# Two stores of gathered rows go to ScalarE's queue, all loads of pairs to SyncE's, and one load of layer 1's weights comes later

**Trace summary.** How to read it: one execution, slowest core, us unless ns; L and a number is a source line. 1 busy time by engine, 2 the same in 40 slices (tenths; PEclk the granted TensorE clock), 3 DMA queues, 4 the chain that set the end, 5 groups by cost and what they waited for, 6 DMA issues and landing times.

```text
span 395.4 us, 5901 instructions; the slowest of 8 cores (393.3 to 395.4 us)
## 1 busy us (share of the span) xinstructions
PE 350.5 (89%) x2363; PEld 346.2 (88%) x2363; DVE 342.6 (87%) x234; ACT 217.8 (55%) x510; POOL 29.8 (8%) x29
## 2 busy tenths in 40 slices
PE   0046599988999999999999999999999999999992
PEld 0045599987999999999999999999999999999992
DVE  1255699999999999999999999999999999999820
ACT  1133456573647474748374656576576767475720
POOL 4778000000000000000000000000000000000000
PEclk9999599999999999999999999999999999999996
DMA  6394879997749775776758283998566463720000
GB/s 188 68 247 114 234 235 257 283 262 181 183 117 215 199 181 168 194 191 159 194 145 225 64 234 97 233 213 202 142 137 183 96 190 87 225 53 0 2 0 0
DMA packets 24099, 63.20 MB, mean 160 GB/s; under 512 B 7415, under 2 KB 12955, under 8 KB 23969
## 3 DMA queue, kind: packets, MB, share of 16 engines
q1 hardware_dynamic: 20079, 57.49, 56.3%
q10 hardware_dynamic: 3226, 5.03, 4.2%
q0 software_dynamic: 768, 0.32, 0.9%
HBM read 60.66 MB, written 2.17 MB: 159 GB/s over the span
## 4 chain that ended last, share of the span: by engine, by line
PE 73%; DMA 11%; DVE 6%; SPq 3%; POOL 2%; issue 2%; ACT 0%; ACTq 0%
PE mix L677 70%; DMA x_rows<-gathered 6%; DMA hidden<-hidden_rows 3%; DVE z_lo L607 3%; POOL gathered L428 2%; DVE z L593 2%; PE mix L692 2%; DMA gathered<-table,table_rows 1%; SPq L287 1%; DVE w_split L560 1%; SPq L295 1%; DMA all_ids<-ids 1%; SPq L316 1%; PE mix L699 0%; DVE mixed L601 0%
## 5 line engine op out<-in xcount | busy, mean ns | idle before, releaser
L677 PE MATMUL mix<-w_split,z_hi 126*128 126x400 f32 (+2 forms) x1104 | 223.4, 352 | 26.7 <-ACT z_hi L450 26.5
L677 PEld LDWEIGHTS mix<-w_split,z_hi 126*128 126x128 f32 (+2 forms) x1104 | 198.8, 191 | 27.2 <-issue 25.6
L450 ACT ACTIVATE z_hi<-z 126x1792 fp32r<-126x1792 f32 (+5 forms) x91 | 136.8, 1503 | 114.0 <-DVE z L593 114.0
L607 DVE TENSOR_TENSOR z_lo<-z,z_hi 126x1792 fp32r<-126x1792 f32 (+5 forms) x91 | 160.7, 1767 | 0.3 <-ACT z_hi L450 0.3
L593 DVE TENSOR_TENSOR z<-fields,hidden 126x1792 f32<-126x1792 f32 (+3 forms) x81 | 144.5, 1783 | 6.5 <-PE mix L677 5.3
L677 PEld LDWEIGHTS mix<-w_split,z_lo 126*128 126x128 f32 (+2 forms) x1104 | 137.5, 193 | 13.9 <-DVE z_lo L607 13.8
L677 PE MATMUL mix<-w_split,z_lo 126*128 126x200 f32 (+2 forms) x1104 | 139.2, 276 | 10.4 <-DVE z_lo L607 10.4
L495 ACT ACTIVATE mix<-mix,bias 100x32 f32<-100x32 f32 x176 | 45.1, 258 | 0.0
L495 ACT ACTIVATION_READ_ACCUMULATOR mix<-mix,bias 100x1 f32 x176 | 36.3, 206 | 0.0
L457 ACT ACTIVATE copied<-mix 128x400 f32<-128x400 f32 x24 | 12.1, 505 | 40.7 <-PE mix L677 28.6
L593 DVE TENSOR_TENSOR z<-pairs,x_own 117x1792 f32<-117x1792 f32 (+2 forms) x10 | 16.4, 1647 | 18.7 <-DMA pairs<-x_rows 18.7
(11 more groups left out here) (23 smaller groups left out, 17.6 us busy)
## 6 DMA issues: line engine op xcount, KB each, us to landing
fields<-x_rows SPq DMA_DIRECT2D x16, 882.0 KB
fields<-x_rows SPq DMA_DIRECT2D x16, 756.0 KB
fields<-x_rows SPq DMA_DIRECT2D x16, 640.0 KB, 12.9
pairs<-x_rows SPq DMA_DIRECT2D x6, 819.0 KB
hidden<-hidden_rows SPq DMA_DIRECT2D x16, 252.0 KB
w_raw<-w SPq DMA_DIRECT2D x3, 700.0 KB, 15.3
hidden<-hidden_rows SPq DMA_DIRECT2D x16, 128.0 KB, 10.9
w_raw<-w SPq DMA_DIRECT2D x3, 600.0 KB, 14.2
```

The lines of the kernel that those rows point to most:

```text
L450: act.activation(z_hi[k % Z_SLOTS][area(k)], z[k % Z_SLOTS][area(k)], ACT.Copy).then_inc(hi_made, 1)
L607: dve.tensor_tensor(z_lo[k % Z_SLOTS][area(k)], z[k % Z_SLOTS][area(k)], z_hi[k % Z_SLOTS][area(k)].bitcast(F32), ALU.subtract).then_inc(l ...
L677: mm = pe.matmul(place[:, b, 0:len(halves) * MIX], part[k % Z_SLOTS][rows, i, P * b:P * (b + 1)], w[layer][rows, halves[0]:halves[-1] + 1, ...
```

**Old kernel.**

| what | value |
|---|---|
| median of 3 runs | 398.08 us |
| the profiled execution | 397.19 us |
| its span (slowest core; all cores 393.3 to 395.4) | 395.4 us |
| TensorE busy | 350.5 us (89%) |
| VectorE busy | 342.6 us (87%) |
| ScalarE busy | 217.8 us (55%) |
| DMA moved | 63.20 MB, mean 160 GB/s |
| chain that ended last: TensorE, DMA, VectorE | 73%, 11%, 6% |

**Task.**

```python
e = jnp.stack([tbl_0[ids[:, 0]], ..., tbl_38[ids[:, 38]]], axis=1)      # (512, 39, 32)
hidden = x = e
for i in range(3):
    z = jnp.einsum('bmd,bnd->bmnd', x, hidden).reshape(B, -1, D)
    cur = jnp.einsum('bcd,co->bod', z, Ws[i]) + bs[i][None, :, None]
    cur = jax.nn.relu(cur)
    if i != 2:
        hidden, direct = (cur[:, :100, :], cur[:, 100:, :])
    else:
        direct = cur
    finals.append(direct)
result = jnp.sum(jnp.concatenate(finals, axis=1), axis=-1)
h = jnp.maximum(jnp.concatenate([result, dense_ctx], axis=1) @ W_top1 + b_top1, 0.0)
h = jnp.maximum(h @ W_top2 + b_top2, 0.0)
y = h @ W_top3
```

**Modification.** All loads of pairs are issued by SyncE, in order of the chunks; chunk 0's was issued by ScalarE. The stores of chunks 2 and 3 are issued by ScalarE: chunk 2's behind the splits at the beginning, chunk 3's behind the second `z_hi`. The second piece of layer 1's weights (600 KB) is loaded by SyncE behind chunk 4's store and split behind pass 3; before, ScalarE issued it behind chunk 0's pairs. The first piece is split on both engines ahead of the first product. Pass 1 is one unit where it was two, and its `z_lo` comes ahead of the next product.

```diff
-HALVED = (0, 1, LAST)
+HALVED = (0, LAST)
...
-EARLY_PIECES = 2
-LO_FIRST = (END_UNIT[0] - 1,)
-SPLIT_BEHIND = {FIRST_UNIT[PASS_OF[1, 0]] - 1 + n: FIRST_PIECE[1] + n for n in range(EARLY_PIECES, LAYER_PIECES)}
-SPLIT_BEHIND |= {1 + n: FIRST_PIECE[1] + n for n in range(EARLY_PIECES)}
+EARLY_PIECES = 1
+LO_FIRST = (END_UNIT[0] - 1, END_UNIT[1] - 1)
+SPLIT_BEHIND = {FIRST_UNIT[PASS_OF[1, 0]] - 1 + n: FIRST_PIECE[1] + n for n in range(EARLY_PIECES + 1, LAYER_PIECES)}
+SPLIT_BEHIND |= {END_UNIT[3] - 1: FIRST_PIECE[1] + EARLY_PIECES}
...
@@ block.sync (store_x is moved out of it and takes the engine)
-            store_x(0)
-            store_x(1)
-            load_pairs(sp, 1)
-            store_x(2)
-            for c in range(2, CHUNKS):
+            store_x(sp, 0)
+            store_x(sp, 1)
+            for c in range(4):
+                load_pairs(sp, c)
+            store_x(sp, 4)
+            load_raw(sp, FIRST_PIECE[1] + EARLY_PIECES)
+            for c in range(4, CHUNKS):
                 if c + 1 < CHUNKS:
-                    store_x(c + 1)
+                    store_x(sp, c + 1)
                 load_pairs(sp, c)
...
@@ block.scalar
-            load_raw(act, FIRST_PIECE[1])
+            for n in range(EARLY_PIECES):
+                load_raw(act, FIRST_PIECE[1] + n)
             for n in range(W0_PIECES):
                 split_hi(n)
-            load_pairs(act, 0)
-            for n in range(1, EARLY_PIECES):
-                load_raw(act, FIRST_PIECE[1] + n)
+            for n in range(EARLY_PIECES):
+                split_hi(FIRST_PIECE[1] + n)
+            store_x(act, 2)
             for k in range(len(UNITS)):
                 make_hi(k)
+                if k == END_UNIT[0] - 1:
+                    store_x(act, 3)
...
@@ block.vector
             for n in range(W0_PIECES):
                 fold(n)
                 split_lo(n)
+            for n in range(EARLY_PIECES):
+                split_lo(FIRST_PIECE[1] + n)
             make_products(0)
             for k in range(len(UNITS)):
                 if k in LO_FIRST:
                     make_lo(k)
-                    split_lo(SPLIT_BEHIND[k])
+                    if k in SPLIT_BEHIND:
+                        split_lo(SPLIT_BEHIND[k])
```

More of the change, by code:

```diff
@@ L279, in load_mirror, with store_x, store @@
                              ).then_inc(mirror_loaded[n], 16)
+        def store_x(engine, c):
+            def store(first, count, row):
+                rows = x_rows[c, row:row + count * GATHER_FIELDS, :].rearrange("f (b d) -> (f b) d", d=DIM)
+                engine.dma_start(rows.rearrange("(q r) d -> r q d", r=GATHER),
+                             gathered[0:GATHER, c, first:first + count]).then_inc(x_stored[c], 16)
+            if c > 0:
+                engine.wait_ge(gathered_chunk[c], 16 * GATHERS)
+                store(0, GATHERS, 0)
+                store(0, REPEATED_GATHERS, FIELDS)
+                return
+            for q in range(GATHERS):
+                engine.wait_ge(gathered_first[q], 16)
+                if q < REPEATED_GATHERS:
+                    first = x_rows[c, q * GATHER_FIELDS, :]
+                    rows = bass.AP(tensor=first.tensor, offset=first.offset,
+                                   ap=[[DIM, GATHER], [FIELDS * CHUNK, 2], [1, DIM]])
+                    engine.dma_start(rows, gathered[0:GATHER, c, q:q + 1].to_broadcast([GATHER, 2, DIM])
+                                 ).then_inc(x_stored[c], 16)
+                else:
+                    store(q, 1, q * GATHER_FIELDS)
         def load_pairs(engine, c):
@@ L310, in _ @@
         def _(sp):
[L311 to L334, removed]
             def load_hidden(g, grid, part):
```

**Outcome.** Change in run time: +0.73%.

The changed kernel takes 401.22 us (median of 6 runs, 399.93 to 402.27) where the kernel before takes 398.06 us in 6 runs on the same chip: a ratio of the means of 1.0073, with a 95% interval of 1.0039 to 1.0108. It is slower by 0.7%; the prediction was 393.9 us.

A forecast was written before the change was run, and what follows sets the result against it. Ahead of TensorE's gapless stretch, VectorE was taken to set the pace from about 41 us, waiting 7.7 us for loads of pairs. Some 4.2 us of that go: 398.1 - 4.2 = 393.9 us, range 389.5 to 398.5 us.

The forecast's parts named there:

- The step that failed: Loads of pairs after chunk 2's: expected to leave earlier by about as much as pairs 2, about 4.2 us.
- The term that was mis-sized: Chunk 2's store on ScalarE's queue: lands in 5.79 us instead of 10.04, so pairs 2 are issued about 4.2 us earlier.
- The piece of weights: Second piece of layer 1's weights, 600 KB, behind chunk 4's store: fills the slack between 30 and 40 us.
- The way to the other side: ScalarE, parked on gathers of chunks 2 and 3, delays first passes' rounding: about 402 us; slower by over 1%: 0.10.
- TensorE is busy without a gap from 104 to 380 us: TensorE's long stretch: nothing there changes; the change can only bring its start forward.
- The DMA engines were not full between 30 and 40 us: DMA engines between 30 and 40 us: waiting, not full, at 115 GB/s and a share of 0.47.
- Chunk 0's pairs, put behind two stores: Load of chunk 0's pairs: costs a few tenths of a microsecond, given back by no competing load of chunk 1.

**Why the prediction was wrong.**

**The main cause of the loss.** Chunk 4's store of gathered rows was moved behind the loads of pairs of chunks 2 and 3 on the same queue. On the slowest core its issue begins at 33.64 us (33.34 before), but its second transfer lands 10.34 us after it was issued; the load of chunk 4's pairs (pairs 4), which needs it, leaves at 45.68 instead of 41.74 us, and VectorE waits 4.25 us for it ahead of pass 4, the pass of chunk 4. Moved alone in the kernel before, this store makes the kernel 0.9% slower (ratio 1.0090), against the 0.7% (1.0073) of the whole change; moved ahead of chunk 3's pairs in the changed kernel, it brings the ratio from 1.0073 to 1.0028. The Trainium skill, on its page "DMA: Bandwidth & Descriptors", section "Queues, rings and completion order", says that on each DMA engine "descriptors are consumed in ring order"; the trace agrees, since most of the small packets show between 42 and 46 us, when the queue has already moved 1.92 MB, about the size of both loads.

**The step that failed.** The forecast took an earlier load of chunk 2's pairs (pairs 2) and expected the later loads "to follow by about as much". It priced chunk 2's store, which the change takes out of the queue, and did not go on to chunk 4's, which the same change puts behind two loads; its delay stands in the sum at nothing. The loads of pairs 2 and 3 did leave 2.6 and 3.7 us earlier (29.0 and 30.7 us on average over the cores, against 31.6 and 34.4), but pairs 4 left 1.7 us later (42.5 against 40.8), and 3.9 us later on the slowest core. VectorE's waits for pairs, 7.7 us together in the kernel before, were to fall by 4.2 us; ahead of passes 2, 3 and 4 of the changed kernel they are 3.32, 3.33 and 4.25 us, together 10.9 us. Because VectorE is busy nearly without a gap behind pass 4, its last long wait is the one that counts: a gain in the waits ahead of it is lost when the last one comes later.

**The term that was mis-sized.** Chunk 2's store on ScalarE's queue was priced at 5.79 us, so that pairs 2 would leave 4.2 us earlier. They left 1.3 us earlier on the slowest core (30.34 against 31.64) and 2.6 us on average. The price was read from the store of chunk 7 in the kernel before, as one with less ahead of it; but that store also had a load of pairs ahead of it in its queue (chunk 5's, issued from 45.92 us, the store from 47.62 us), so the row did not show what a store takes with nothing ahead. A queue of its own did not make the store land sooner after its issue: over the eight cores pairs 2 left 5.3 to 10.7 us after it, 7.9 on average, where before it was 4.8 to 10.4 us, 7.2 on average. The gain came from the earlier issue, at 21.1 instead of 24.4 us on average. On the slowest core the store was issued at 19.64 us, and its 520 packets ran among those of the pairs of chunks 0 and 1. The queues of that core between 22 and 28 us (packets, MB, share; q10 is ScalarE's, q0 the gathers'):

```profile
q1 hardware_dynamic: 413, 1.35, 67.5%
q0 software_dynamic: 162, 0.07, 11.4%
q10 hardware_dynamic: 518, 0.06, 7.3%
```

The same section of the Trainium skill says that an engine takes turns between the queues that have work for it, a packet at a time; the lines agree as far as they go, with 518 packets of the store beside 413 of the loads in the same 6 us.

**The piece of weights.** The forecast let the 600 KB piece fill slack between 30 and 40 us and cost nothing. It was issued at 35.91 us, behind both loads, and by 42 us the queue had moved about as much as the loads alone, so most of the piece moved later. Its split of 1.40 us was indeed moved out of a time in which VectorE waited anyway (before, it ended ahead of the wait of 4.74 us) into one in which it has none. With this piece alone put back to its old place, the ratio goes from 1.0073 to 1.0064, so it is the small part, and within the intervals.

**The way to the other side** that the forecast named, ScalarE parked on the gathers of chunks 2 and 3, was not it: ScalarE has issued chunk 3's store by 28.4 us on the slowest core, and the product that it rounds next is ready only at 32.2.

**What held.** TensorE is busy without a gap from 104 to 380 us in both traces, so only the start moves the end; on the slowest cores, VectorE's first product of layer 1 begins 3.4 us later and the span ends 3.9 us later. The DMA engines were not full between 30 and 40 us in either trace (shares of 0.47 and 0.59). Chunk 0's pairs, put behind two stores, cost a few tenths of a microsecond, as forecast: the first product of layer 0 begins 0.5 us later on average over the cores (23.2 against 22.6 us). With chunk 4's store ahead of chunk 3's pairs and the piece of weights put back, the kernel comes to the time of the kernel before (ratio 1.0010), not under it, although its pairs 4 leave earlier (37.6 us on average, against 40.8). What holds it there is open: it is not the pace of the gathers, since with nine of the 24 left out the ratio is 0.9993 (0.9969 to 1.0017).

**What to carry to other kernels.**

When a queue is reordered, ask of every small store that a later load waits for what now stands ahead of it, and not only of the one that the trace shows as the longest wait: here one place in the queue for one store was worth 0.9%. When a reordering shortens the first of several waits, follow the chain to the last wait ahead of the stretch without slack; here that one set the end. Work that fits into a wait should be moved out of it with care: the split of 1.40 us now stands where VectorE has no idle time, though taking it out again was worth only 0.1 to 0.2%, within the noise.

**What the runs showed that was not expected.**

A queue of its own did little for a small store. On the slowest core chunk 2's 65 KB, issued at 19.64 us with no other transfer of ScalarE's queue under way, let pairs 2 go at 30.34 us, 10.7 us later, about as long as the 10.04 us behind a load on the shared queue; on average over the cores it was 7.9 us, against 7.2 before.

GpSimd's instructions for the gathers differ in length, and not simply with the load on the DMA engines. In the trace after, on the slowest core, 16 of the 24 take 0.98 us and the longest 2.58 us. One of 0.98 us began at 25.40 us, and from 25 to 26 us the packets of SyncE's queue had a share of 71.6%; what makes the others long is not shown. The longest ones, 1.63 to 2.58 us, belong to chunks 5 to 7, and the runs without these gathers show that their length does not set the time here.
